# Decoder block on one core: merged scans, biases by ScalarE, loops written out

### What does this kernel compute?

```python
# state-space layer: 512 channels, 16 states, 1024 tokens of each of 4 sequences
dt = softplus(proj[..., -1:] * W_dt[:, 0] + b_dt)
A = -exp(A_log)
def step(h, inp):
    dt_t, Bt, Ct, xt = inp
    dA = exp(dt_t[..., None] * A)
    h = dA * h + (xt * dt_t)[..., None] * Bt[:, None, :]
    y = einsum('bdn,bn->bd', h, Ct)
    return h, y
y = ys + x_ssm * D_param            # the skip product
y = (y * silu(z)) @ W_out.T
...
# experts, all four computed for every token
h = relu(layernorm(xf @ w1 + b1) * g1 + be1)
o = layernorm(h @ w2 + b2) * g2 + be2
```

### Which lines change?

- The scans of two channel tiles become one of 512 columns. The first decay of each tile is set to zero once, so that the scan starts afresh at column 256; what the carry gives to a tile's first column, exp(dt A) of that column times the carried state, is worked out on ScalarE and GpSimd for the whole chunk (`first_dA`, `inject`) and added to that column of `bu_ps` by a VectorE addition of 128x2 (`add_carry`), in chunks that don't begin a sequence.
- The experts' biases are written into PSUM by ScalarE (`preset`) from a broadcast copy in SBUF, in place of the matmuls with ones; the bf16 split of the biases at the start of the second part goes.
- Both hardware loops are written out.
- The skip product stands at step 8 instead of 1, softplus of ScalarE at 12 instead of 13, and split, dt and u of GpSimd a step or two earlier.
- `xT` of the second part shares the buffer `x1T`.

```diff
+        SKIP_AT = 8
+        first_dA = sb("first_dA", [P, 2, NS, CT])
+        inject = sb("inject", [P, NS, CT])
 ...
-            turn((None, 0), prepare=True, finish=False, settle=False)
-            turn((None, 1), prepare=True, finish=True, settle=False)
-            with eng.Fori(0, BATCH - 1) as b:
-                for r in range(2, CPB + 2):
-                    turn((b, r), prepare=True, finish=True, settle=True)
-            for r in range(NCH - CPB + 2, NCH):
-                turn((None, r), prepare=r + 1 < NCH, finish=True, settle=True)
+            for r in range(NCH):
+                turn((None, r), prepare=r + 1 < NCH, finish=r >= 1, settle=r >= 2)
 ...
-                if n == 1:
+                if n == SKIP_AT:
 ...
+            def first_decay(k):
+                act.wait_ge(s_arg, at(k, 1, 1))
+                nc.scalar.activation(first_dA[:, k[1] % 2, :, :], first_dA[:, k[1] % 2, :, :], ACT.Exp).then_inc(s_dA, 1)
 ...
-                    nc.scalar.activation(decay[:, n % RING, j, :], dt_sb[:, i[1] % 2, j, :], ACT.Exp,
+                    nc.scalar.activation(decay[:, n % RING, j, 1:], dt_sb[:, i[1] % 2, j, 1:], ACT.Exp,
 ...
-                             (12, lambda: terms(k, 3)), (13, lambda: softplus(k)),
+                             (12, lambda: terms(k, 3)), (12, lambda: softplus(k)),
 ...
+                if prepare:
+                    work.append((15, lambda: first_decay(k)))
 ...
+            def first_arg(k):
+                q = k[1] % 2
+                pool.wait_ge(s_dt, at(k, 1, 1))
+                nc.gpsimd.tensor_tensor(first_dA[:, q, :, :], dt_sb[:, q, :, 0].unsqueeze(1).to_broadcast([P, NS, CT]),
+                                        negA[:, :].rearrange("p (j n) -> p n j", n=NS), ALU.mult).then_inc(s_arg, 1)
+
+            def injections(k, first, last):
+                if k[1] % CPB == 0:
+                    pool.sem_inc(s_inj, 1)
+                    return
+                if first == 0:
+                    pool.wait_ge(s_dA, at(k, 1, 1))
+                pool.wait_ge(s_carry, at(k, NS, last - NS))
+                nc.gpsimd.tensor_tensor(inject[:, first:last, :], first_dA[:, k[1] % 2, first:last, :],
+                                        carry[:, first:last, :], ALU.mult).then_inc(s_inj, 1)
 ...
-                    work += [(9, lambda: split(k, 0)), (11, lambda: split(k, 1)), (11, lambda: make_dt(k)),
-                             (12, lambda: make_u(k))]
+                    work += [(8, lambda: split(k, 0)), (10, lambda: make_dt(k)), (10, lambda: first_arg(k)),
+                             (10, lambda: split(k, 1)), (11, lambda: make_u(k)),
+                             (12, lambda: injections(k, 0, NS - RING))]
+                work.append((4, lambda: injections(i, NS - RING, NS)))
 ...
+            nc.gpsimd.memset(decay[:, :, :, 0], 0.0).then_inc(s_zero, 1)
 ...
+            def add_carry(i, n, h):
+                m = 2 * n + h
+                if i[1] % CPB == 0:
+                    return
+                ...
+                begin = bu_ps[m % 3][:, :].rearrange("p (j n) -> p j n", j=2)[:, :, 0]
+                nc.vector.tensor_tensor(begin, begin, inject[:, n, 2 * h:2 * h + 2], ALU.add).then_inc(s_bu, 1)
 ...
-                for e in range(2):
-                    j = 2 * h + e
-                    dve.wait_ge(s_decay, at(i, NS * CT, n * CT + j + 1))
-                    nc.vector.tensor_tensor_scan(state[:, n % RING, j, :], decay[:, n % RING, j, :],
-                                                 bu_ps[m % 3][:, e * TC:(e + 1) * TC],
-                                                 carry[:, n, j:j + 1] if c else 0.0, ALU.mult, ALU.add).then_inc(s_scan, 1)
+                pair = slice(2 * h, 2 * h + 2)
+                nc.vector.tensor_tensor_scan(state[:, n % RING, pair, :].rearrange("p j n -> p (j n)"),
+                                             decay[:, n % RING, pair, :].rearrange("p j n -> p (j n)"),
+                                             bu_ps[m % 3][:, :], 0.0, ALU.mult, ALU.add).then_inc(s_scan, 1)
 ...
                 make_bu(i, n, 1)
                 between(4 * n)
                 scans(i, n, 0)
+                add_carry(i, n, 1)
                 between(4 * n + 1)
                 if n + 1 < NS:
                     make_bu(i, n + 1, 0)
 ...
                 scans(i, n, 1)
+                if n + 1 < NS:
+                    add_carry(i, n + 1, 0)
+                elif prepare:
+                    add_carry(shift(i, 1), 0, 0)
 ...
-        xT = sb("xT2_sb", [P, KT, L])
+        xT = x1T
 ...
-            turn(0, True, False)
-            with eng.Fori(1, BATCH - 1) as b:
-                turn(b, True, True)
-            turn(BATCH - 1, False, True)
+            for b in range(BATCH):
+                turn(b, b + 1 < BATCH, b > 0)
 ...
-                        nc.tensor.matmul(dst, ones3_sb[:, :], brow[:, h * HALF:(h + 1) * HALF], start=True, stop=False)
 ...
-                            if e % 2 == 0:
-                                nc.tensor.matmul(ps[:, 2 * (t % 2) + e // 2, :], ones3_sb[:, :],
-                                                 brow[:, E * DM + e * DM:E * DM + (e + 2) * DM],
-                                                 start=True, stop=False, skip_group_check=True)
 ...
+                def preset(t):
+                    ...
+                    nc.scalar.activation(ps[:, 2 * (t % 2):2 * (t % 2) + 2, :],
+                                         biases[:, t // TT, :].rearrange("p (a n) -> p a n", a=2),
+                                         ACT.Copy).then_inc(s_pre, 1)
 ...
                     nc.scalar.activation(big[:, t // TG, t % TG, :].rearrange("p (a n) -> p a n", a=2),
                                          ps[:, 2 * (t % 2):2 * (t % 2) + 2, :], ACT.Copy).then_inc(s_l1c, 1)
+                    preset(t + 2)
 ...
                         nc.scalar.activation(big[:, n, i, :].rearrange("p (a n) -> p a n", a=2),
                                              ps[:, 2 * (t % 2):2 * (t % 2) + 2, :], ACT.Copy).then_inc(s_l2c, 1)
+                        if t + 2 < TT:
+                            preset(TT + t + 2)
```

More of the change, by code:

```diff
@@ L145, in mamba_block @@
         s_carry = sem("s_carry")
+        s_arg = sem("s_arg")
+        s_dA = sem("s_dA")
+        s_inj = sem("s_inj")
+        s_zero = sem("s_zero")
         s_sc = sem("s_sc")
@@ L332, in b_row @@
                     pe.wait_ge(s_split, at(i, 2, 2))
-                pe.wait_ge(s_bu, at(i, 2 * NS, 2 * n + 2))
+                pe.wait_ge(s_bu, at(i, 4 * NS, 4 * n + 4))
                 nc.tensor.matmul(b_ps[n % 2][:, 0:TC], sel_bc_sb[:, n, :], parts[:, i[1] % 2, :], start=True, stop=True)\
@@ L480, in step @@
                             act.wait_ge(s_dt, at(i, 1, 1))
-                        act.wait_ge(s_scan, at(i, NS * CT, n * CT + CT))
+                        act.wait_ge(s_scan, at(i, 2 * NS, 2 * n + 2))
                         if n >= RING or not is_first(i):
@@ L506, in turn @@
                             what()
-            act.sem_inc(s_scan, RING * CT)
+            act.sem_inc(s_scan, RING * 2)
+            act.wait_ge(s_zero, 1)
             act.sem_inc(s_y, 32)
@@ L522, in _ @@
             next_lead(first)
+            first_decay(first)
             act.wait_ge(s_par, 2)
@@ L546, in make_u @@
                 nc.gpsimd.tensor_tensor(u_sb[:, q, :, :], dt_sb[:, q, :, :], xs[:, q, :, :], ALU.mult).then_inc(s_u, 1)
+            def first_arg(k):
+                q = k[1] % 2
+                if is_first(k):
+                    pool.wait_ge(s_par, 2)
+                pool.wait_ge(s_dt, at(k, 1, 1))
[10 more added lines that the diff above has]
+                                        carry[:, first:last, :], ALU.mult).then_inc(s_inj, 1)
             def split(k, step):
@@ L602, in turn @@
                         pool.wait_ge(s_cb[q][n // (NS // 2)], loads(i))
-                    pool.wait_ge(s_scan, at(i, NS * CT, (RING + n + 1) * CT))
+                    pool.wait_ge(s_scan, at(i, 2 * NS, (RING + n + 1) * 2))
                     pool.wait_ge(s_sum, at(i, NS, n + 1))
@@ L622, in _ @@
             make_u(first)
+            first_arg(first)
+            injections(first, 0, NS - RING)
             turns(pool, turn)
@@ L650, in make_bu @@
                     dve.wait_ge(s_b, at(i, NS, n + 1))
-                dve.wait_ge(s_scan, at(i, NS * CT, RING * CT + 2 * (m - (1 if m < 2 else 2))))
+                dve.wait_ge(s_scan, at(i, 2 * NS, RING * 2 + m - (1 if m < 2 else 2)))
                 nc.vector.tensor_tensor(bu_ps[m % 3][:, :].rearrange("p (j n) -> p j n", j=2),
@@ L655, in make_bu @@
                                         b_ps[n % 2][:, 0:TC].unsqueeze(1).to_broadcast([P, 2, TC]),
-                                        ALU.mult).then_inc(s_bu, 1)
+                                        ALU.mult).then_inc(s_bu, 1 if i[1] % CPB else 2)
+            def add_carry(i, n, h):
+                m = 2 * n + h
```

(72 more changed lines are left out.)

7 lines of the change are left out of this document (2 added, 5 removed).

### Where does the old version spend its time?

One profiled execution on the slowest core, in us unless ns is written; L12 is line 12 of the kernel. 1 busy time (PEld: TensorE's weight loads), 2 busy tenths in 40 slices (PEclk: granted clock), 3 DMA queues, 4 the chain that ended last, 5 costly groups with the idle time before them and its releaser, 6 DMA issues. The chain is left out here.

```text
span 1885.8 us, 26716 instructions
## 1 busy us (share of the span) xinstructions
PE 1511.5 (80%) x8112; PEld 1073.2 (57%) x8112; DVE 1483.3 (79%) x2801; ACT 1043.4 (55%) x2290; POOL 907.7 (48%) x717
## 2 busy tenths in 40 slices
PE   4777788777877787778866679988998899889890
PEld 3666667665766666666755344546455645564470
DVE  1899999999999999999999353386458645864478
ACT  3667866786668766877664215226622662266151
POOL 0677767776777777777776100003600360036005
PEclk9888899988988898889876779999999999999895
DMA  3311110111011101111010300100020001000000
GB/s 129 118 47 51 63 37 27 63 64 52 12 63 62 63 3 62 62 63 34 24 57 12 124 1 1 49 1 1 1 71 1 2 1 45 1 1 1 23 0 23
DMA packets 38437, 71.24 MB, mean 38 GB/s; under 512 B 3697, under 2 KB 31954, under 8 KB 33970
## 3 DMA queue, kind: packets, MB, share of 16 engines
q1 hardware_dynamic: 38290, 69.45, 11.0%
HBM read 60.79 MB, written 8.65 MB: 37 GB/s over the span
## 5 line engine op out<-in xcount | busy, mean ns | idle before, releaser
L605 POOL TENSOR_TENSOR state_c<-state,c_bc 128x1024 f32<-128x1024 f32 x256 | 603.3, 2361 | 232.9 <-DVE state L668 220.1
L668 DVE TENSOR_TENSOR_SCAN state<-decay,carry,bu_ps 128x256 f32<-128x256 f32 x768 | 528.6, 730 | 0.0
L485 ACT ACTIVATE decay<-dt_sb,negA 128x256 f32<-128x256 f32 x1024 | 433.8, 498 | 3.1 <-issue 3.1
L1277 POOL TENSOR_TENSOR big<-big,g_sb 128x1024 f32<-128x1024 f32 x29 | 77.8, 2681 | 628.5 <-ACT big L1179 626.9
L653 DVE TENSOR_TENSOR bu_ps<-u_sb,b_ps 128x512 f32<-128x512 f32 x512 | 346.1, 676 | 43.4 <-POOL u_sb L546 37.2
L350 PE MATMUL y_ps<-ident_sb,state_c 128*128 128x128 f32 x2048 | 306.6, 299 | 20.8 <-DVE yg L636 12.9
L350 PEld LDWEIGHTS y_ps<-ident_sb,state_c 128*128 128x128 f32 x2048 | 265.7, 156 | 52.1 <-POOL state_c L605 25.0
L271 PE MATMUL w_ps<-xT_sb,w_conv 128*128 128x256 f32 (+1 forms) x1024 | 235.9, 384 | 12.9 <-DVE w_conv L706 11.9
L271 PEld LDWEIGHTS w_ps<-xT_sb,w_conv 128*128 128x128 f32 x1024 | 191.8, 192 | 39.0 <-DVE w_conv L706 11.9
L668 DVE TENSOR_TENSOR_SCAN state<-decay,bu_ps 128x256 f32<-128x256 f32 x256 | 160.6, 669 | 0.0
L334 PE MATMUL b_ps<-parts,sel_bc_sb 96*128 96x256 bf16 x256 | 77.0, 302 | 102.7 <-DVE bu_ps L653 92.9
(11 more groups left out here) (165 smaller groups left out, 2388.6 us busy)
## 6 DMA issues: line engine op xcount, KB each, us to landing
c_bc<-c_scratch SPq DMA_DIRECT2D x32, 1024.0 KB, 6.3
res<-in_x SPq DMA_DIRECT2D x16, 256.0 KB, 2.8
x_scratch<-res SPq DMA_DIRECT2D x16, 256.0 KB, 7.3
stage<-x_scratch SPq DMA_DIRECT2D x4, 1024.0 KB, 7.9
xa<-x_scratch SPq DMA_DIRECT2D x4, 1024.0 KB, 5.9
out_x<-acc SPq DMA_DIRECT2D x4, 1024.0 KB, 4.5
xT_sb<-in_xT SPq DMA_DIRECT2D x12, 259.0 KB, 3.0
w_sb<-in_w SPq DMA_DIRECT2D x2, 1024.0 KB, 13.5
```

The source lines that it names most:

```text
L485: nc.scalar.activation(decay[:, n % RING, j, :], dt_sb[:, i[1] % 2, j, :], ACT.Exp, scale=negA[:, j * NS + n:j * NS + n + 1]).then_inc(s_d ...
L605: nc.gpsimd.tensor_tensor(state_c[:, n % RING, :, :], state[:, n % RING, :, :], c_bc[:, q, n, :].unsqueeze(1).to_broadcast([P, CT, TC]), A ...
L668: nc.vector.tensor_tensor_scan(state[:, n % RING, j, :], decay[:, n % RING, j, :], bu_ps[m % 3][:, e * TC:(e + 1) * TC], carry[:, n, j:j + ...
```

### How long did it take before?

| what | value |
|---|---|
| median of three runs | 1890.12 us |
| the profiled execution, its own time | 1887.57 us |
| its span | 1885.8 us |
| mean granted clock of TensorE | 0.891 |
| TensorE matmul, busy | 1511.5 us (80%) |
| VectorE, busy | 1483.3 us (79%) |
| ScalarE, busy | 1043.4 us (55%) |
| GpSimd, busy | 907.7 us (48%) |
| from 60 to 1170 us: VectorE, TensorE, GpSimd, ScalarE busy | 1020.8, 866.0, 732.3, 726.9 us of 1110 |
| from 1240 to 1880 us: VectorE, TensorE, GpSimd, ScalarE busy | 414.2, 550.7, 166.6, 278.0 us of 640 |

### What happened to the run time?

The kernel now needs 2.4% less time.

The changed kernel takes 1846.44 us (median), against 1890.99 us for the kernel before on the same chips: 0.976 of it, 95% interval 0.9734 to 0.9786, 44.6 us less. The forecast was 1820 us, 1797 to 1850.

The account below looks back on a forecast made before the run. It took VectorE to bound the state-space chunks and TensorE the expert layers: 1890 - 35 (pairs with a carry) - 8 (without) - 24 (expert biases) - 3 (loop ends, bias split) = 1820 us, between 1797 and 1850.

Parts of the forecast that it names:

- Moving dt, u and the skip product moves only slack: State-space chunks: shifting these GpSimd and TensorE steps was expected to touch only idle time; no gain or loss counted.
- still have room at the faster pace: State-space chunks: GpSimd, about three quarters busy, and TensorE, four fifths, were expected to keep up with faster VectorE.
- Net 24 us: Expert layers: 128 bias matmuls of 0.22 us save 28 us, less 1 us a batch for one unhidden ScalarE preset.
- Loop ends and the bias split, perhaps 3 us: Hardware loop ends and VectorE's split of the expert biases: removing them was expected to give perhaps 3 us.
- The strongest way to the other side: Small additions cost 0.25 us each, 64 presets of 1.02 us delay TensorE: kernel near 1945 us; chance of slower 0.04.

### Why the time fell by 44 us and not by 70

**The main cause: VectorE paced the state-space layer, and merging two scans made its work on a pair of channel tiles 0.1 us shorter; this came through to the time because other engines' work had been moved out of the way.** The prediction gave the chunks 43 us: 0.09 us for each of 384 pairs of tiles with a carry, 0.06 us for each of 128 without. The pair went from 1.88 to 1.78 us and from 1.75 to 1.71 us, 44 us in all; the kernel reached the end of this part 36.8 us sooner, since VectorE's waits in it grew from 6.8 to 13.2 us, those for TensorE's row of B from 2.7 to 12.3 us. The sizes of the parts were a little off each way: the merged scan takes 1.13 us, not 1.11, and the small addition 0.05 us, not 0.09. With the scans apart again the kernel took 1877.9 us against 1846.4.

**"Moving dt, u and the skip product moves only slack" was wrong.** It left the sum unharmed only because the change did move them. With merged scans and all of them at their old steps the kernel took 1876.4 us, 30 us more: nearly the whole gain of the scans is gone. With the skip product alone at its old step it took 1869.4 us, with softplus, split, dt and u alone at theirs 1854.1 us. The reason is in TensorE's order. A step with a convolution takes it 4.45 us; VectorE's step shrank from 3.75 to 3.55 us, so TensorE gets late faster, and 1.8 us of skip product at the same place makes the projection late, then split, dt and GpSimd's products (each 1.8 us late), and VectorE pauses for the row of B: 27.0 us in all with only the skip product moved back, against 12.3. An average of four fifths busy said nothing of these few steps, and "still have room at the faster pace" was read from it. The two changes need each other. From VectorE's first product to its last this part took 977.8 us before; 973.2 us with the moved steps and the old scans; 970.1 us with merged scans and the old steps; 940.4 us with both. The loops were written out in the last three, so by themselves they can't be worth much, but that wasn't measured.

**"Net 24 us" for the expert layers was the step that failed: it was 7.4 us.** The prediction took the 28 us that 128 bias matmuls held TensorE and gave 4 back for one ScalarE preset a batch that isn't hidden. With the biases by matmul again the kernel took 1853.9 us, 7.5 us more. On TensorE the 28 us were real: where it runs without a wait, a tile went from 3.87 to 3.43 us, 0.22 us for each of its two bias matmuls. But with no biases at all, neither by matmul nor by preset, the second part got only 15.4 us shorter than with matmuls, for TensorE isn't what paces the first expert layer. In three batches VectorE is 98% busy there: six of one batch's eight tiles took 37.2 us before and 35.9 us after, and 35.9 us without biases, where 2.6 us of matmuls were gone. In the last batch TensorE did get its 2.6 us, and then waited 2.31 us for VectorE's last normalisation, where it hadn't waited before. The gate and first layer of that batch are 3.1 us shorter, near the 3.5 us forecast, but that is luck: 2.6 us of it are the gate, whose granted clock was 0.83 against 0.50.

The presets then cost 6.9 us by the profiles, where the prediction allowed 4. The 1 us ahead of the ReLU copies of each batch is there (TensorE waits 1.56 us, not 0.47). And three stages of attention scores got 1.2 us longer each: with the presets ScalarE hands its normalised tiles to GpSimd 1.0 us later, a small VectorE operation ended only with GpSimd's product (in the last batch it took 1.82 us instead of 0.48), and ScalarE and TensorE waited for what came of it. What is left is of the size of the differences in granted clock between stages, and wasn't taken apart.

**"Loop ends and the bias split, perhaps 3 us".** The split was worth nothing: the stage that holds it takes 51.9 us with it, in the kernel before, and 51.9 without. The loops alone weren't measured.

**The strongest way to the other side** didn't come about: an addition takes 0.05 us, not 0.25, and of 64 presets of 1.03 us most were hidden.

### What carries over to other kernels?

When the pacing engine gets faster by a few per cent, look at the others step by step, not at their mean busy share: with steps of 4.45 us on TensorE among steps of 3.55 us on VectorE, the place of 1.8 us of work was worth 23 us over 16 chunks. And a small instruction that is taken off a busy engine is worth its time only where no other engine is equally full, and where the stage doesn't end with a wait for another engine. When a row of a stage table agrees with the forecast, look at its granted clock before believing it.

### What did the runs show of the hardware?

- A scan of 512 columns takes VectorE 1.13 us from start to start, one of 256 columns 0.58 us (0.59 with another scan behind it), and a product of 512 columns 0.58 to 0.60 us: a scan costs twice as much as a product for each column. The Trainium skill says so too, in "DVE: opcode table, instruction layouts, handler registers and perf-mode slots", section "6. Datapath and trigger behaviour": the built-in scan runs at half throughput. The trace agrees.
- Two elements a partition, read and written in PSUM, cost VectorE 0.05 us from start to start (643.38 to 643.43), though the record is 0.15 us long. A carry given to a scan as an operand cost more, 0.06 us for each scan (1.29 against 1.17 us for two).
- A VectorE operation on 128x16 that took 0.17 us when it began after GpSimd's product of 128x1024 had ended (biases by matmul) took 0.4 to 1.8 us when it began during that product, and ended with it within 0.05 us, in three batches of two kernels.
- The low level of TensorE's clock came at nearly the same place of many chunks, at their end (granted clock 0.59 to 0.76 in the last 7 us). The same state-space code ended at 1035.8, 1038.4 and 1042.5 us in three profiles, with mean granted clocks of 0.880, 0.875 and 0.874; 2.5 us of the 6.7 were there already at VectorE's first product.
